# Reordering the instruction streams of all five engines in an eight-core vision-tower kernel

## The edit

The five order strings are laid out anew. The pieces and their number, their code, the semaphores and the buffers are those of before; single pieces or runs of up to eight have been moved past others. On SyncE `a0.fill` goes ahead of `t1.load` and `a0.loads`, and `c0.loads` goes from ahead of `a0.fetch.1` to behind `a1.fetch.1`. On TensorE `t1.halves.1` and `t1.join` go ahead of or into the first maxima, `a0.rows.0` goes behind some maxima of the next group, and in all attention stages the interleaving of `max`, `score` and `prod` differs by a few pieces. The strings of ScalarE, VectorE and GpSimd follow. Cut to the whole of SyncE's string and the openings and ends of others:

```diff
 SYNC_ORDER = """
-t0.load t1.load a0.loads a0.stack.1 c0.loads a0.fetch.1 a0.fill a0.rows.0 m0.loads a0.rows.1-2 a1.stack.0 a1.fetch.0
-a1.stack.1 a0.rows.3 a1.fetch.1 a1.rows.0-3 c0.stack.0 c0.fetch.0 c0.stack.1 c0.fetch.1 c0.rows.0 c1.stack.0
-c1.fetch.0 s0.loads c0.rows.1 c1.stack.1 a0.end c1.fetch.1 c1.rows.0-1 s0.add_h.0-1 s1.add_h.0-1 c0.end s1.finish
+t0.load a0.fill t1.load a0.loads a0.stack.1 a0.fetch.1 a0.rows.0 m0.loads a0.rows.1-2 a1.stack.0 a1.fetch.0 a1.stack.1
+a0.rows.3 a1.fetch.1 c0.loads a1.rows.0-3 c0.stack.0 c0.fetch.0 c0.stack.1 c0.fetch.1 c0.rows.0 c1.stack.0 c1.fetch.0
+s0.loads c0.rows.1 c1.stack.1 c1.fetch.1 c1.rows.0-1 s0.add_h.0-1 s1.add_h.0-1 c0.end a0.end s1.finish
 """
 SCALAR_ORDER = """
-t0.halves.0-1 a0.xt.0-1 a0.qk.0 a0.top.0 t1.halves.0 a0.qk.1 a0.top.1 a0.expand.0-2 a0.rows.0 a0.expand.4 t1.halves.1
-a0.expand.5-6 a0.exp.0.0-3 a0.exp.1.0-3 a0.exp.2.0-2 a0.rows.1 a0.exp.2.3 a0.exp.3.0-3 a0.exp.4.0-3 a0.exp.5.0
...
+t0.halves.0-1 a0.xt.0-1 a0.qk.0 a0.top.0 t1.halves.0 a0.qk.1 a0.top.1 t1.halves.1 a0.expand.0-2 a0.expand.4-6
+a0.rows.0 a0.exp.0.0-3 a0.exp.1.0-3 a0.rows.1 a0.exp.2.0-3 a0.exp.3.0-3 a0.exp.4.0 a0.keep.0 a0.exp.4.1-3 a0.exp.5.0-3
...
 """
 TENSOR_ORDER = """
-t0.load t0.halves.0-1 t0.join.0-1 t1.halves.0 a0.xt.0-1 a0.qk.0-1 a0.v a0.expand.0-3 a0.max.0.0-15 t1.halves.1
-a0.rows.0 a0.expand.4-7 t1.join.0 a0.max.1.0-2 t1.join.1 a0.max.1.3-8 a0.score.0.0 a0.max.1.9-12 a0.score.0.1
...
-s1.spread.6 s1.turn.5 s1.spread.7 s0.add_h.0-1 s1.turn.6 s1.means s1.qk s1.v_out s1.scores s1.turn_p s1.turn.7
-s1.outputs s1.spread_out s1.add_h.0-1
+t0.load t0.halves.0-1 t0.join.0-1 t1.halves.0 a0.xt.0-1 a0.qk.0-1 t1.halves.1 a0.expand.0-3 a0.v a0.max.0.0 t1.join.0
+a0.max.0.1-14 t1.join.1 a0.max.0.15 a0.expand.4-7 a0.max.1.0-6 a0.rows.0 a0.max.1.7-14 a0.score.0.0 a0.max.1.15
...
+s1.turn.5 s1.means s1.turn.6 s1.qk s1.v_out s1.scores s1.turn_p s1.turn.7 s1.outputs s1.spread_out s1.add_h.0-1
 """
 VECTOR_ORDER = """
-a0.consts t0.load t0.join.0 a0.ln.0.0-1 t0.join.1 a0.ln.0.2 a0.ln.1.0 a0.ln.0.3 a0.ln.1.1 a0.ln.0.4 a0.ln.1.2-4
-a0.scale.0-1 a0.parts.0.0-2 a0.expand.0 a0.expand.2-3 a0.max.0.0-13 a0.v_add a0.max.0.14-15 a0.part.0.0-4 a0.expand.4
...
+a0.consts t0.load t0.join.0 a0.ln.0.0 t0.join.1 a0.ln.0.1 a0.ln.1.0 a0.ln.0.2 a0.ln.1.1 a0.ln.0.3-4 a0.ln.1.2-4
+a0.scale.0-1 a0.parts.0.0-2 a0.expand.0 a0.expand.2-3 a0.v_add a0.max.0.0-15 t1.join.0-1 a1.ln.0.0 a1.ln.1.0
...
 """
```

More of the change, by code:

```diff
@@ L1642 @@
[L1642 to L1646, removed]
@@ L1652 @@
[L1652 to L1656, removed]
@@ L1657 @@
[L1657 to L1661, removed]
@@ L1662 @@
-s0.v_out s1.exp.3 s1.keep.0 s0.exps s1.keep.1 s0.turn_p s1.exp.4 s1.keep.2 s1.exp.5-7 s1.keep.3 s0.spread_out
-s1.keep.4-5 s1.sums s1.keep.6 s1.qk s1.v_out s1.exps s1.turn_p s1.keep.7 s1.spread_out
+t0.halves.0-1 a0.xt.0-1 a0.qk.0 a0.top.0 t1.halves.0 a0.qk.1 a0.top.1 t1.halves.1 a0.expand.0-2 a0.expand.4-6
+a0.rows.0 a0.exp.0.0-3 a0.exp.1.0-3 a0.rows.1 a0.exp.2.0-3 a0.exp.3.0-3 a0.exp.4.0 a0.keep.0 a0.exp.4.1-3 a0.exp.5.0-3
+a0.exp.6.0-1 a0.rows.2 a0.exp.6.2-3 a1.xt.0 a0.exp.7.0-2 a1.qk.0 a1.top.0 a0.exp.7.3 a0.exp.8.0-3 a0.keep.1
@@ new lines @@
+m0.relu.22-25 m0.gates.11 m0.relu.26 m1.gt m0.relu.27 m0.gates.12 m0.relu.28 m0.gates.13 c0.xt.0 m0.relu.29-30 c0.qk.0
+c0.top.0 m0.relu.31 m0.gates.14 m1.relu.0 m0.gates.15 m1.relu.1-2 m1.gates.0-1 m1.relu.3-8 m1.gates.2 m1.relu.9-11
+c0.xt.1 m1.gates.3 c0.qk.1 c0.top.1 m1.relu.12 m1.gates.4 m1.relu.13-14 m1.gates.5-6 m1.relu.15-16 m1.gates.7
+m1.relu.17 m1.gates.8 m1.relu.18-19 m1.gates.9 m1.relu.20-21 m1.gates.10 m1.relu.22-25 m1.gates.11 m1.relu.26
+m1.gates.12 m1.relu.27-28 m1.gates.13 m1.relu.29-31 m1.gates.14 c0.rows.0 c1.xt.0 m1.gates.15 c1.qk.0 c0.exp.0.0
@@ L1687 @@
[L1687 to L1690, removed]
-a1.max.3.0 a0.proj a1.score.3.0-1 a1.prod.1-2 a1.score.3.2 a1.max.3.1 a1.score.3.3 a1.score.4.0 a1.max.3.2
@@ L1717 @@
-c0.max.0.31 m1.first.24 c0.max.1.0 m1.second.11 c0.max.1.1 m1.gates.12 c0.max.1.2 m1.first.25 c0.max.1.3 m1.gates.13
-m1.first.26-27 c0.max.1.4 m1.second.12 c0.max.1.5-6 m1.first.28-29 c0.max.1.7 m1.second.13 c0.max.1.8-9 m1.gates.14
-c0.rows.0 c0.max.1.10 m1.first.30 c0.max.1.11-12 c1.xt.0 c0.max.1.13 c1.qk.0 c0.max.1.14 m1.first.31 m1.gates.15
-c0.max.1.15-16 m1.second.14 c0.max.1.17 m1.second.15 c0.max.1.18-20 c0.score.0.0-2 c0.max.1.21 c0.score.0.3 m1.joined1
-c0.score.1.0-2 c0.max.1.22 c0.score.1.3 c0.score.2.0 c0.max.1.23 c0.prod.0 c0.max.1.24 c0.score.2.1-3 c0.prod.1
@@ new lines @@
+a1.max.1.13 a0.score.18.1-2 a1.max.1.14-15 a0.score.18.3 a0.sec.2 a1.max.2.0 a0.score.19.0-1 a1.max.2.1-2
+a0.score.19.2 a0.prod.17-18 a0.score.19.3 a1.max.2.3 a0.score.20.0 a1.max.2.4 a0.score.20.1 a1.max.2.5 a0.score.20.2
+a1.max.2.6 a0.prod.19 a1.max.2.7 a0.score.20.3 a1.max.2.8 a0.score.21.0 a1.max.2.9 a0.score.21.1 a1.max.2.10
+a0.score.21.2-3 a1.max.2.11 a0.score.22.0 a1.max.2.12 a1.rows.0 a0.prod.20 a0.score.22.1-2 a1.max.2.13-14
+a0.score.22.3 a1.max.2.15 a0.score.23.0-1 a0.prod.21-22 a0.score.23.2 a1.max.2.16-17 a0.score.23.3 a1.max.2.18
@@ new lines @@
+a1.score.0.0-1 a1.max.2.19-21 a1.score.0.2 a1.max.2.22 a1.score.0.3 a1.max.2.23 a0.prod.23 a1.max.2.24 a1.score.1.0
+a1.max.2.25 a1.score.1.1 a1.max.2.26-27 a1.score.1.2 a1.max.2.28 a1.score.1.3 a1.rows.1 a1.prod.0 a1.score.2.0
+a1.max.2.29 a1.score.2.1-2 a1.max.2.30-31 a1.score.2.3 a0.sec.3 a1.max.3.0 a1.score.3.0-1 a1.max.3.1 a1.prod.1-2 a0.yt
+a1.score.3.2 a1.max.3.2 a1.score.3.3 a1.score.4.0 a1.max.3.3-4 a1.score.4.1 a1.max.3.5 a1.score.4.2 a1.prod.3
+a1.score.4.3 a1.max.3.6-7 a1.score.5.0 a0.proj a1.score.5.1 a1.max.3.8 a1.score.5.2 a1.max.3.9 a1.score.5.3
@@ new lines @@
+a1.score.6.0 a1.prod.4 a1.rows.2 a1.max.3.10 a1.score.6.1 a1.max.3.11 a1.score.6.2 a1.max.3.12 a1.score.6.3
+a1.score.7.0 a1.max.3.13 a1.score.7.1 a1.prod.5-6 a1.score.7.2-3 a1.max.3.14-15 a1.score.8.0-2 a1.max.3.16-17 a1.sec.0
+a1.score.8.3 a1.max.3.18 a1.prod.7 a1.max.3.19-21 a1.score.9.0-2 a1.prod.8 a1.score.9.3 a1.max.3.22 a1.score.10.0-1
+a1.max.3.23-24 a1.score.10.2 a1.max.3.25-26 a1.score.10.3 a1.score.11.0 a1.max.3.27 a1.score.11.1 a1.prod.9-10
+a1.score.11.2-3 a1.max.3.28 a1.score.12.0 a1.max.3.29 a1.score.12.1 a1.max.3.30-31 a1.score.12.2-3 a1.score.13.0
@@ new lines @@
+a1.prod.11 a1.score.13.1-2 a1.prod.12 a1.rows.3 a1.score.13.3 a1.score.14.0-1 m0.turn0 a1.score.14.2-3 a1.prod.13
+a1.score.15.0-2 a1.prod.14 a1.score.15.3 a1.score.16.0-1 a1.sec.1 a1.score.16.2-3 a1.score.17.0 a1.prod.15
+a1.score.17.1-2 m0.turn1 a1.score.17.3 a1.score.18.0 a1.prod.16 m0.logits a1.score.18.1-3 a1.prod.17 a1.score.19.0-2
+a1.prod.18 a1.score.19.3 a1.score.20.0-1 a1.sec.2 a1.score.20.2-3 a1.prod.19 a1.score.21.0-2 a1.prod.20 a1.score.21.3
+a1.score.22.0-3 a1.prod.21 a1.score.23.0 m0.gt a1.score.23.1-3 a1.prod.22-23 m0.first.0-1 a1.sec.3 m0.first.2
@@ new lines @@
+m0.second.0 m0.first.3 a1.yt m0.gates.0 m0.first.4-5 a1.proj m0.first.6 m0.gates.1 m0.second.1 m0.first.7 m0.gates.2
+m0.first.8-9 m0.gates.3 m0.second.2-3 m0.gates.4 m0.first.10-11 m0.gates.5 m0.second.4-5 m0.first.12-13 m1.turn0
+m0.first.14-15 m0.second.6 m1.turn1 m0.first.16 m0.gates.6 m0.first.17 m1.logits m0.gates.7 m0.second.7-8 m0.gates.8
+m0.first.18-19 m0.gates.9 m0.joined0 m0.first.20-21 m0.gates.10 m0.second.9-10 m0.first.22-23 m0.gates.11
+m0.first.24-25 m0.second.11 m0.first.26 m0.gates.12 m0.first.27 m1.gt m0.first.28 m0.second.12-13 m0.gates.13 c0.xt.0
@@ new lines @@
+m0.first.29-30 c0.qk.0 m0.first.31 m1.first.0 m0.gates.14 m0.second.14 m1.first.1 m0.gates.15 m0.second.15 m1.gates.0
+m1.first.2-3 m1.second.0 m1.gates.1 m0.joined1 m1.first.4-5 m1.second.1 m1.first.6-7 m1.gates.2 m1.first.8-9
+m1.second.2-3 m1.first.10 m1.gates.3 m1.first.11 c0.max.0.0-1 c0.xt.1 m1.first.12 c0.qk.1 c0.max.0.2-3 m1.second.4-5
+c0.max.0.4 m1.gates.4 m1.first.13 c0.max.0.5 m1.first.14 c0.max.0.6 m1.gates.5 c0.v c0.max.0.7 m1.gates.6 c0.max.0.8
+m1.first.15 c0.max.0.9-10 m1.first.16 c0.max.0.11 m1.gates.7 m1.first.17 c0.max.0.12 m1.second.6 c0.max.0.13-14
@@ new lines @@
+m1.second.7 m1.gates.8 c0.max.0.15 m1.second.8 m1.first.18 m1.gates.9 c0.max.0.16-17 m1.first.19 c0.max.0.18
+m1.joined0 c0.max.0.19-20 m1.gates.10 m1.first.20 c0.max.0.21 m1.first.21 c0.max.0.22 m1.first.22 c0.max.0.23
+m1.second.9 c0.max.0.24 m1.first.23 c0.max.0.25-26 m1.second.10 c0.max.0.27 m1.first.24 c0.max.0.28-29 m1.first.25
+c0.max.0.30 m1.first.26 c0.max.0.31 c0.max.1.0 m1.gates.11 c0.max.1.1 m1.second.11 c0.max.1.2-3 m1.first.27
+m1.gates.12 c0.max.1.4 m1.first.28 c0.max.1.5 m1.second.12-13 c0.max.1.6 m1.gates.13 c0.max.1.7 m1.first.29-30
@@ new lines @@
+m1.gates.14 c0.max.1.8 m1.first.31 c0.max.1.9-10 c0.rows.0 m1.second.14 c0.max.1.11 c1.xt.0 c0.max.1.12 m1.gates.15
+m1.second.15 c0.max.1.13 c1.qk.0 c0.max.1.14 c0.score.0.0-1 c0.max.1.15 c0.score.0.2 c0.max.1.16 c0.score.0.3
+c0.max.1.17 m1.joined1 c0.max.1.18 c0.score.1.0-2 c0.prod.0 c0.score.1.3 c0.max.1.19-20 c0.score.2.0-2 c0.prod.1
```

(37 more changed lines are left out.)

202 lines of the change are left out of this document (79 added, 123 removed).

## The computation

```python
h = tok(x, W)                       # patches of 16, real FFT, matmul: (B, 1024, 64)
h = h + attn0(layernorm(h))         # 8 heads of 8, causal softmax, projection
h = h + moe(layernorm(h))           # 16 experts, top 2, relu(x w1 + b1) w2 + b2, layernorm
h = h + attn1(layernorm(h))         # 4 heads of 16, full softmax, projection
h = h + slice(layernorm(h))         # 8 heads, 64 slices, attention among slices, back to tokens

def attn0(x):
    q, k, v = split(x @ w_qkv + b_qkv)
    att = einsum('bhqd,bhkd->bhqk', q, k) / sqrt(HD)
    att = softmax(where(causal, att, -inf))
    return einsum('bhqk,bhkd->bhqd', att, v) @ w_proj + b_proj
```

## Baseline

| | value |
|---|---|
| median of 3 runs | 472.96 us |
| slowest core (5) of the profiled execution | 487.3 us span |
| core 1 of the same execution | 473.0 us span, granted clock 0.986 |
| spans of the eight cores | 467.4 to 487.3 us |
| busy on the slowest core: PE, DVE, ACT, POOL | 95%, 70%, 57%, 30% |
| chain that ended last: PE, DVE, DMA, ACT | 73%, 12%, 4%, 4% |

### Profiler output for the unedited kernel

One profiled execution on the slowest core, in us unless ns is written; L12 is line 12 of the kernel. 1 busy time (PEld: TensorE's weight loads), 2 busy tenths in 40 slices (PEclk: granted clock), 3 DMA queues, 4 the chain that ended last, 5 costly groups with the idle time before them and its releaser, 6 DMA issues.

```text
span 487.3 us, 7924 instructions; the slowest of 8 cores (467.4 to 487.3 us)
## 1 busy us (share of the span) xinstructions
...
## 2 busy tenths in 40 slices
...
DMA packets 17705, 21.64 MB, mean 44 GB/s; under 512 B 7331, under 2 KB 15179, under 8 KB 17026
## 3 DMA queue, kind: packets, MB, share of 16 engines
q1 hardware_dynamic: 17234, 19.95, 16.0%
q0 software_dynamic: 432, 1.18, 0.8%
...
...
## 4 chain that ended last, share of the span: by engine, by line
PE 73%; DVE 12%; DMA 4%; ACT 4%; issue 2%; POOL 2%; SPq 2%; ACTq 0%; POOLq 0%; DVEq 0%
PE banks L651 13%; PE banks L670 12%; PE banks L622 12%; DVE attn_mxp L762 7%; PE banks L1040 6%; PE banks L990 4%; PE banks L254 3%; DMA attn_ks<-attn_stack 3%; ACT attn_probs L555 2%; PE banks L1487 2%; PE banks L1387 2%; PE banks L673 2%; PE banks L1507 1%; PE banks L625 1%; SPq L489 1%
## 5 line engine op out<-in xcount | busy, mean ns | idle before, releaser
L762 DVE TENSOR_REDUCE attn_mxp<-banks 128x1 f32<-128x512 f32 (+3 forms) x320 | 179.6, 604 | 32.4 <-PE banks L622 17.0
L555 ACT ACTIVATE attn_probs<-banks 128x512 f32<-128x512 f32 (+3 forms) x320 | 153.1, 542 | 76.4 <-PE banks L673 29.6
L622 PE MATMUL banks<-attn_ks,attn_qs 99*128 99x512 bf16 (+4 forms) x320 | 108.9, 378 | 6.8 <-DVE attn_mxp L762 2.8
L670 PE MATMUL banks<-attn_qs,attn_ks 99*128 99x512 bf16 (+4 forms) x320 | 102.9, 369 | 1.5 <-ACT attn_probs L555 1.1
L73 POOL TENSOR_TENSOR norm_stat<-norm_stat,norm_mhalf 128x4 f32<-128x4 f32 x16 | 16.9, 1059 | 214.0 <-DVE norm_stat L67 213.9
L651 PE MATMUL banks<-attn_probs,attn_v 128*32 128x512 f32 (+3 forms) x640 | 79.0, 578 | 0.1
L622 PEld LDWEIGHTS banks<-attn_ks,attn_qs 128*128 128x128 bf16 (+1 forms) x320 | 31.8, 103 | 65.1 <-DVE attn_mxp L762 42.3
L969 ACT ACTIVATE moe_hs<-banks,moe_b 128x512 f32<-128x512 f32 x64 | 43.1, 690 | 24.8 <-PE banks L1040 21.7
L670 PEld LDWEIGHTS banks<-attn_qs,attn_ks 128*128 128x128 bf16 (+1 forms) x320 | 30.7, 101 | 60.7 <-ACT attn_probs L555 42.7
L1040 PE MATMUL banks<-norm_xt,moe_w1p 128*128 128x512 bf16 x192 | 49.5, 380 | 0.2 <-ACT moe_hs L969 0.2
L923 POOL TENSOR_TENSOR moe_yt<-moe_yt,moe_yw 128x512 f32<-128x512 f32 x28 | 35.9, 1284 | 34.9 <-DVE moe_yw L1139 33.9
...
## 6 DMA issues: line engine op xcount, KB each, us to landing
...
```

Source lines behind the costliest of these rows:

```text
L555: act_e.activation(probs[:, GH * slot + j, 0:w], scores_t[:, n % SCORES, 0:w], ACT.Exp, scale=SCALE).then_inc(exp_done, 1)
L622: r = pe.matmul(out[:, 0:w], qs[b][0:K, qt // QT, hh // PACK, P * (qt % QT):P * (qt % QT) + P], ks[b][0:K, kh, hh, 0:w], start=True, stop= ...
L670: r = pe.matmul(into, ks[b][0:K, kt // 4, h0 + j, P * (kt % 4):P * (kt % 4) + P], qs[b][0:K, qh, (h0 + j) // PACK, q0 - 512 * qh:512], sta ...
L762: dve.tensor_reduce(mxp[:, k % 4, j, qt % QT, kh:kh + 1], banks[:, plan.bank[n], 0:w], AX.X, ALU.max)\
```

## A guess before measuring

TensorE was taken as the bound, its matmuls busy 441.69 of 473.0 us, leaving about 31 us of waits. 4 us from the opening and 1.5 us from the rest gave 473 - 5.5 = 467.5 us, range 460 to 476.

## On the chip

The edit hardly moved the run time (-0.47%).

The new order takes 471.48 us (median of 20 runs, 469.87 at best) against 473.99 us (20 runs) of the old one beside it. The ratio is 0.9953, with a 95% interval of 0.9936 to 0.9971: faster by half a per cent, about 2.2 us, where 1.15% had been forecast.

What follows compares the result with a forecast made beforehand.

Steps and rivals of the forecast that it cites:

- 4 us from the opening: First 60 us: about a third of 12.3 us of TensorE idle, plus about 1 us of slow clock less moved work.
- 1.5 us from everything behind it: After the first 60 us: another 1.5 us gained from the rest of the kernel.
- an earlier fetch: SyncE, opening: without attention 1's constants, the fetch of image 1's second half, at 46.02 us, starts up to 6.8 us earlier.
- less idle time: TensorE, first 60 us: about a third of 12.3 us idle won back; moving image 1's embedding earlier keeps it busier.
- a better clock: TensorE, opening: granted clock 0.91 from 20 to 60 us; about 1 us of slow clock won back.
- held up behind it: SyncE, opening: first maxima rows go out only after the fetch at 46.02 us and the 2.42 us fill at 48.62.
- the forecast's counter-case: Opening: early fill lands attention 0's constants some 5 us late, first transpose waits, clock lost: 478 us; slower by over 1%, 0.15.
- one thin spread: Behind the opening: 19 us of TensorE idle over 413 us; interleaving gives back about what it takes, within 3 us.

## Looking back

### Why the forecast had the right direction and more than twice the size

The forecast was 467.5 us, 5.5 us less than 473: 4 us from the opening (the first 60 us), 1.5 us from everything behind it. The ratio measured is 0.9953, about 2.2 us.

The step that failed is the size of the opening, 4 us put on an earlier fetch, less idle time and a better clock. The new order up to the first score, with the old one behind it, took 0.9991 of the old kernel's time (0.9954 to 1.0029); its median core gained 0.7 to 1.0 us, and the first expert matmul came 1.3 us earlier (187.4 instead of 188.7 us). SyncE's string alone gave the same 1.3 us at that mark and nothing at the end (469.2 against 468.8 us). Three steps of the forecast's reckoning came out otherwise; what each is worth was measured for the second alone.

- The fetch of the first image's second half was counted up to 6.8 us earlier, and came 3.3 us earlier (42.75 against 46.02 us). The constants of attention 1 took that time at SyncE, but with them gone the fetch waits 3.4 us for its own input to be stored. And the first maxima rows, which the forecast saw held up behind it, went out later, at 53.10 instead of 51.09 us: the new strings put them behind more maxima.
- The fill (the constant rows of ones) in front holds back the constants of the first attention, as the forecast's counter-case said, only smaller than its 5 us: TensorE waits 1.98 us for the mask ahead of its first transposes. With the fill put back the cores of the profile end at 465.4 instead of 466.4 us (medians), those of all runs at 465.7.
- No clock was won. The forecast added 1 us for it, and the granted clock of core 1 from 20 to 60 us went from 0.91 to 0.86. Of its first 60 us a core of the new kernel spends 3.4 to 10.2 us at the lower level (mean of eight 6.4), one of the old 0 to 10.2 (mean of six 4.0). All eight profiled cores of the new kernel have a fall to the lower level that begins at 47 to 52 us; from 40 to 50 us TensorE is busy for 6.3 to 7.4 us on them, on the six of the old kernel for 9.0 to 9.6. How dear such a stretch is, two moved pieces of TensorE and ScalarE in the old kernel showed: TensorE busy for 6.22 of 10 us, then the clock at 0.63 over 14 us, and a time of 1.008 of the old one.

The term for everything behind the opening came out near its 1.5 us by luck: it is the difference of two larger ones, 2.5 to 3 us won and 1.9 us lost, which the forecast had as one thin spread. The main cause of the measured gain is the new interleaving of maxima, scores and products from 55 to 185 us: put alone between the old opening and the old rest, it brought the first expert matmul from 188.7 to 185.6 us and the median core from 468.7 to 465.8. TensorE's idle time from 56 to 187 us shrank from 5.2 to 2.6 us (medians), and the waits of its weight loads for VectorE's maxima from 17.2 to 10.7 us (one core each; most of these waits are hidden behind running matmuls). A part of this, a gap of 1.37 us behind a VectorE piece that GpSimd held for 1.82 us, is gone with GpSimd's weight pieces; how much of the 3 us that part makes was not isolated. Opening and interleaving together bring 4.2 us on the median core (468.7 to 464.5), about what they bring apart (1.0 and 2.9).

Against it stands a loss behind attention 0. From the first expert matmul to the end the new order needs 282.1 us, the old one 280.2; over the profiles of all runs the medians are 282.3 (20 cores) and 280.5 (54). The combination of the new order up to the end of attention 0 and the old order behind it took 0.9916 of the old kernel's time (0.9893 to 0.994), the whole new order 0.9953: the new order of the experts, attention 1 and the slice stage gives back about 1.9 us. By stage, as medians of each profile, the slice stage takes 69.9 to 70.7 us in the three with the new order there and 69.2 in the eight with the old, the experts 113.2 to 113.4 against 112.4 to 113.0, and attention 1 98.3 to 99.5 against 98.1 to 99.3, which can't be told apart. The slice stage's share can be read in its gaps. TensorE in the new kernel, core 7:

```profile
400.21 1.16 PE L752 MATMUL banks<-attn_wp,attn_yt 128*128 128x128 f32 x8 [0.69 <-ACT attn_yt L593]
...
407.79 0.66 PE L1401 MATMUL banks<-ident,sl_wn 128*128 128x128 f32 x4 [1.67 <-POOL sl_wn L1273]
```

and in the kernel before, core 7:

```profile
401.66 1.16 PE L752 MATMUL banks<-attn_wp,attn_yt 128*128 128x128 f32 x8 [0.25 <-ACT attn_yt L593]
...
404.68 0.63 PE L1401 MATMUL banks<-ident,sl_wn 128*128 128x128 f32 x4 [0.78 <-ACT sl_wt L1325]
```

The projection now follows the transpose that it needs with nothing between them, 0.69 instead of 0.25 us, and the next gap has grown from 0.78 to 1.67 us. For the experts the traces offer two causes that no run isolated. TensorE stands 1.01 us at 222 to 227 us in all eight cores of the new kernel, for a piece of the gates that VectorE's new order puts behind others; the six of the old have no gap over 0.6 us there. And more VectorE pieces are held beside GpSimd's additions: in the 113 us from the first expert matmul on, 11 pieces (waits left out) take at least 0.3 us more than the median of their like, 9.4 us in all, against 5 or 6 pieces and 3.6 to 4.4 us in the kernel before. One of them, in the new kernel on core 7, with GpSimd's piece and TensorE's gap:

```profile
292.85 1.27 DVE L784 TENSOR_TENSOR attn_mparts<-attn_mrest,attn_mparts 128x16 bf16<-128x16 f32 x1
...
292.80 1.28 POOL L923 TENSOR_TENSOR moe_yt<-moe_yt,moe_yw 128x512 f32<-128x512 f32 x1
...
294.17 0.24 PE L631 MATMUL banks<-identb,attn_mparts 128*48 128x128 bf16 x1 [0.80 <-DVE attn_mparts L784]
```

The page "SBUF — State Buffer" of the Trainium skill, section "Who interferes with whom", says that "A DVE instruction with two SBUF inputs contends with a GpSimd instruction that reads SBUF", and calls the pair of ports that the two share an exclusive lock. DVE is VectorE. The traces agree for this piece: it has two SBUF inputs, starts 0.05 us after GpSimd's and takes 1.27 us, and alone it takes 0.17. Beyond it they agree in part. Over all eleven profiles the piece took 1.08 to 1.27 us in the 32 cases in which it started behind a GpSimd addition or subtraction on 512 numbers a row, and 0.16 to 0.18 us in the 64 in which it ran beside a GpSimd piece on 4 numbers a row, also from SBUF, that took 1.0 us. Here the measurement decides: the small GpSimd piece did not hold it.

The gain of the typical core reaches the metric, the slowest of eight, nearly whole: 2.3 us on the median core (468.7 or 468.8 to 466.4), about 2.2 us in the time. Late falls of the clock add scatter to both kernels. With the old order behind attention 0 some cores of most profiles have one between 250 and 340 us (four of eight with the new opening, two and none of eight in the two profiles with the new order through attention 0), and such cores need 3.1 us more from the first expert matmul to the end (283.3 against 280.3 us, medians of 14 and 40). The fall itself, 3.4 us at half the clock, can make at most 1.7 of them.
